# Weighting gathered rows on ScalarE, tile by tile, in a graph layer with residual and layer norm

## The chip, the cores and the metric

One Trainium2 chip, and of it one core. The metric is device time in microseconds (us) of one execution, the median of several; lower is better.

## The reference, cut to what matters

100,000 nodes with 128 features, 50,000 edges sorted by destination, 64 features per edge, four heads (H) of 32 features (F).

```
h = x @ W_node                       # as 4 heads of 32
e = edge_attr @ W_edge
score = s_src[src] + s_dst[dst] + s_edge        # each a dot product with a part of attn
score = leaky_relu(score, 0.2)
alpha = segment_softmax(score, dst)
agg = segment_sum(alpha[..., None] * h[src], dst)
out = layernorm(x + agg / max(degree, 1))
```

Nearly all nodes need only their own layer norm. Those that are the destination of an edge also get the weighted mean of their messages.

## The kernel before, in words

The edges are cut into 391 tiles of 128 (one edge per partition), and 23 tiles (GT) make a group; there are 17 groups. One round handles two groups at a time: the projections and the softmax of group i, and the sums of group i - 1. Rounds 1 to 14 are a hardware loop whose body is two rounds; rounds 0, 15, 16 and 17 stand outside. A round has 23 steps s. Each engine runs its own instruction list, and semaphores order them.

- GpSimd issues two indirect DMAs per tile, which gather the rows of x of the 128 sources (xs) and of the 128 destinations (xd), L368. The gather of tile t of group i may start when that tile of group i - 2 has left its buffer (z_full). After the 782 gathers it issues 391 indirect scatters (L387), each of 128 finished rows to the output.
- TensorE, in the first 12 steps (s = 0 to 11, AS = 12) of a round, turns two tiles' gathered rows and edge features for the step after (turn_in L424 and L425, turn_edges L437) and multiplies them with the weights (project, L447 to L452). In all 23 steps it sums one tile of the group before (add_up, L472 and L474): a 128 x 128 matrix that says which edges share a destination, times the messages hb, plus the same for the carry (prev) of the tile before. spread_dst (L461) prepares that matrix. From s = 12 on it also does the small transposes of the softmax (softmax_turn, L479 to L498) and six transposes per step that only keep it busy (L504). At the end of a round it turns the next round's first tiles.
- ScalarE, in the first 12 steps, copies the turned rows and edge features out of PSUM (copy_turned, L576 xT and L580 eT) and the projected rows h with their scores to hb (copy_h, L586). It takes the square root for the layer norm (L546), two exponentials at s = 15 (L610, L611), and normalizes 51 node rows a round, 40 of them in s = 12 to 22 and the rest in the first three steps of the next round (L550), after which it issues their store.
- VectorE makes the statistics of the layer norm (L916) in the first 11 steps, the softmax of group i in the steps 12 to 22 (softmax, steps -1 to 10), and in every step the carry (L870), the matrix same (L860), the normalized sum zb (L880) and the residual sum (z_plus, L887). Its softmax copies the weights from PSUM to wgt, and in softmax steps 6 to 10 (s = 18 to 22) multiplies all 23 tiles of hb by them in five instructions (messages, L850). The last of these lets TensorE start the sums of this group in the next round.
- SyncE issues the plain loads and stores: nodes, edge features, and z_dram, where the sums of edge tiles (zb) wait for their own layer norm. These rows are loaded again (L312), normalized and scattered in the rounds from 15 on.

Of the kernel before, what the change touches and what calls it, by code (L numbers as in the profile page):

```python
# [1 line left out]

# [9 lines left out]
P = 128  # L26
# [5 lines left out]
def gnn_residual_layernorm(nc, x, src, dst, edge_attr, w_node, w_edge, attn, out):  # L32
# [32 lines left out]
    with ExitStack() as ctx:  # L65
# [78 lines left out]
        r_dloc = sb("r_dloc", [1, HR, GT + 1])  # L144
        r_den = sb("r_den", [1, HR, GT + 1])
        r_din = sb("r_din", [1, HR, GT])
        wgt = sb("wgt", [P, HR, GT])
        fac = [sb(f"fac{b}", [P, HR, GT]) for b in range(2)]
        den = sb("den", [P, HR, GT])
        rec = sb("rec", [P, H, GT])  # L150
# [43 lines left out]
        prev_full = sem("prev_full")  # L194
        sum_full = sem("sum_full")
        msg_full = sem("msg_full")
        z_mul = sem("z_mul")
        z_full = sem("z_full")
        z_out = [sem(f"z_out{b}") for b in range(2)]
# [199 lines left out]
        def _(pe):  # L399
# [64 lines left out]
            def add_up(i, par, t):  # L464
                k = i * GT + t
                b = (par * GT + t) % 2
                pe.wait_ge(same_full, k + 1)
                if t == 0:
                    pe.wait_ge(msg_full, i + 1)
                else:  # L470
                    pe.wait_ge(z_mul, k - 1)
                pe.matmul(sums[b][:, 0:D], same[b][:, 0, :], hb[par][:, t, 0:D], start=True, stop=False)  # L472
                pe.wait_ge(prev_full, k + 1)
                pe.matmul(sums[b][:, 0:D], same[b][:, 1, :], prev[b][:], start=False, stop=True).then_inc(sum_full, 1)  # L474
# [67 lines left out]
        @block.scalar  # L542
        def _(act):
            def std_of(n, cols, parts=P):
                act.wait_ge(var_full, n + 1)
                act.activation(st_std[0:parts, 0:cols], st_var[0:parts, 0:cols], ACT.Sqrt, scale=1.0 / D,  # L546
                               bias=eps_t[0:parts, :]).then_inc(std_full, 1)

            def norm(row, r, parts=P):
                return act.activation(row, row, ACT.Identity, scale=rstd[0:parts, r:r + 1],  # L550
                                      bias=nbias[0:parts, r:r + 1])


            std_of(0, TR, TP)
            act.wait_ge(rstd_full, 1)
            for r in range(TR):
                last = norm(xn[1][0:TP, r, :], r, TP)
            last.then_inc(x_norm, 1)
            act.wait_ge(x_norm, 1)
            act.dma_start(out_rest, xn[1][0:TP, 0:TR, :]).then_inc(rest_out, 16)  # L560

            def norm_batch(i, par, nodes, rows, first, last):
                for r in range(first, last):
                    ins = norm(xn[par][:, r, :], r)
                    if not nodes:
                        ins.then_inc(z_norm, 1)
                if nodes and last == rows:
                    ins.then_inc(x_norm, 1)
                    act.wait_ge(x_norm, i + 2)
                    act.dma_start(out_nodes[:, bass.ds(i * XR, XR), :], xn[par][:]).then_inc(x_out[par], 16)  # L570

            def copy_turned(i, m):
                k, b = i * AS + m, m % 2
                n = min(2, GT - 2 * m)
                act.wait_ge(turned_full, k + 1)
                act.activation(xT[b][:].rearrange("p (w u e) -> p w u e", w=2, u=2)[:, :, 0:n, :],  # L576
                               turned[b][:].rearrange("p (w u e) -> p w u e", w=2, u=2)[:, :, 0:n, :],
                               ACT.Copy).then_inc(xT_full, 1)
                act.wait_ge(eturned_full, k + 1)
                act.activation(eT[b][0:n * DE, :], hs_ps[b][0:n * DE, 3 * P:4 * P], ACT.Copy).then_inc(eT_full, 1)  # L580

            def copy_h(i, par, m):
                k, b = i * AS + m, m % 2
                n = min(2, GT - 2 * m)
                act.wait_ge(hs_full, k + 1)
                act.activation(hb[par][:, 2 * m:2 * m + n, :].rearrange("p t c -> p (t c)"),  # L586
                               hs_ps[b][:, 0:n * HW], ACT.Copy).then_inc(h_full, 1)

            over = 3

            def norm_part(i, par, nodes, k):
                rows, parts = (XR if nodes else ZT), GT - AS + over
                norm_batch(i, par, nodes, rows, rows * k // parts, rows * (k + 1) // parts)

            def round_(i, par, uses, edges=True, nodes=True, more=True, before=True, nodes_before=True):


                rows = XR if nodes else ZT
                for s in range(GT):
                    if edges and s < AS:  # L600
                        if s + 1 < AS:
                            copy_turned(i, s + 1)
                        copy_h(i, par, s)
                    if s == AS - 1:
                        std_of(i + 1, rows)
                    if s == AS:
                        act.wait_ge(rstd_full, i + 2)
                    if edges and s == AS + 3:
                        act.wait_ge(arg_full, i + 1)
                        act.activation(s_exp[:], s_arg[:], ACT.Exp).then_inc(exp_full, 1)  # L610
                        act.activation(c_fac[:], s_max[:, 0:1], ACT.Exp, scale=-1.0, bias=c_max[:]).then_inc(exp_full, 1)  # L611
                    if s == GT - 1 and more:
                        copy_turned(i + 1, 0)
                    if s >= AS:
                        norm_part(i, par, nodes, s - AS)
                    elif s < over and before:
                        norm_part(i - 1, 1 - par, nodes_before, GT - AS + s)

            copy_turned(0, 0)
            round_(0, 0, 0, before=False)  # L620
            in_pairs(act, 1, NX, round_)
            round_(NG - 2, 1, 0, nodes=False)
            round_(NG - 1, 0, 0, nodes=False, more=False, nodes_before=False)
            round_(NG, 1, 0, edges=False, nodes=False, more=False, nodes_before=False)
            for k in range(over):
                norm_part(NG, 1, False, GT - AS + k)
            for q in range(3, NZ):
                rows = min(ZT, ET - q * ZT)
                std_of(NX + q + 1, rows)
                act.wait_ge(rstd_full, NX + q + 2)  # L630
                norm_batch(NX + q, (NX + q) % 2, False, rows, 0, rows)
# [3 lines left out]
        def _(dve):  # L635
# [119 lines left out]
            def softmax(i, par, step, beside):  # L755
# [52 lines left out]
                elif step == 5:  # L808
# [2 lines left out]
                                         stage[0:1, 2 * RR:3 * RR].rearrange("o (h t) -> o h t", h=HR)))  # L811
                    fork(dve.tensor_copy(r_wfac[:, :, 1:GT + 1],
                                         stage[0:1, 3 * RR:4 * RR].rearrange("o (h t) -> o h t", h=HR)))
                    fork(dve.tensor_copy(wgt[:].rearrange("p h t -> p (h t)"), stage[:, 0:RR]))
                    after(Chain.n - 1)
                    fork(dve.tensor_tensor_scan(r_den[:].rearrange("o h t -> o (h t)"),
                                                r_wfac[:].rearrange("o h t -> o (h t)"),
# [5 lines left out]
                elif step == 6:  # L823
                    dve.wait_ge(stage_pe, n + 5)
                    fork(dve.tensor_tensor(c_den[:], stage[0:RR, 0:1], c_fac[:], ALU.mult))
                    beside()
                    after(Chain.n)
                    dve.scalar_tensor_tensor(s_dtot[:], s_first[:], c_den[:], s_den[:], ALU.mult,
                                             ALU.add).then_inc(stage_dve, 1)
                    dve.tensor_copy(dst_now[par][:], dst2[:, bass.ds(i * GT, GT), :]).then_inc(dst_ready, 1)  # L830
                    messages(par, step)
                elif step == 7:
                    dve.wait_ge(stage_pe, n + 6)

                    fork(dve.tensor_scalar(den[:].rearrange("p h t -> p (h t)"), stage[:, 0:RR], 0.5, None, ALU.max))
                    beside()
                    after(Chain.n)
                    fork(dve.tensor_tensor(rec[:], den[:, 0:H, :], den[:, H:HR, :].to_broadcast([P, H, GT]), ALU.mult))
                    messages(par, step)
                    after(Chain.n)  # L840
                    fork(dve.reciprocal(nrm[par][:], rec[:]))
                else:
                    beside()
                    messages(par, step)

            def messages(par, step):

                a, b = [GT * w // 16 for w in (0, 4, 5, 9, 13, 16)][step - 6:step - 4]
                msg = hb[par][:, a:b, 0:D].rearrange("p t (h f) -> p t h f", h=H)
                ins = dve.tensor_tensor(msg, msg, wgt[:, 0:H, a:b].rearrange("p h t -> p t h").unsqueeze(3)  # L850
                                        .to_broadcast([P, b - a, H, F]), ALU.mult)
                if b == GT:
                    ins.then_inc(msg_full, 1)

            def match(i, par, t):

# [129 lines left out]
```

## Time and profile before

| | |
|---|---|
| median of 3 runs | 1520.34 us (1515.47 to 1521.26) |
| span of the profiled execution, its own time on the page | 1515.8 us |
| instructions | 23879 |
| TensorE busy | 851.9 us, 56% |
| VectorE busy | 842.9 us, 56% |
| ScalarE busy | 745.5 us, 49% |
| GpSimd busy | 1150.8 us, 76% |
| mean granted TensorE clock | 0.795 of 2.4 GHz |

PE is TensorE's matrix multiply, PEld its weight load, DVE VectorE, ACT ScalarE, POOL GpSimd, SP SyncE. Busy time does not count an engine's issuing of instructions. "idle ... <- X" names what ended an engine's idle time. A releaser named "issue" means that the engine waited for nothing that the profile shows. L368 is line 368 of the kernel before. Times are from the start of the span unless said otherwise.

### The profile page before, as it was taken

The numbers are of one execution on the slowest core, as the hardware profiler recorded it, in microseconds if no ns is written. First come the engines' busy times: TensorE is split into PE (matmuls) and PEld (weight loads), VectorE is DVE, ScalarE is ACT, GpSimd is POOL, SyncE is SP. The second block draws the span as 40 slices with busy tenths as digits, with TensorE's granted clock in tenths as the row PEclk, the third lists the DMA queues.
The fourth block names the chain that finished last, engine by engine and source line by source line (L and its number), as shares of the span: only waits on it lengthen the run. The fifth ranks groups of instructions, "written<-read, shape, count | busy, mean of one in ns | idle before, by whom it ended". The sixth has DMA issues, their size and how long they took to land.

```text
span 1515.8 us, 23879 instructions
## 1 busy us (share of the span) xinstructions
PE 851.9 (56%) x6238; PEld 794.0 (52%) x6238; DVE 842.9 (56%) x3618; ACT 745.5 (49%) x1882; POOL 1150.8 (76%) x1185
## 2 busy tenths in 40 slices
PE   3768689769778877877888788884240000000000
PEld 3758678768778777876877787783230000000000
DVE  6058588777776875876877768855352202112100
ACT  3267466566655764765756647545044043042220
POOL 6777777777777777777777777777777777777776
PEclk9999999998998998999999979978565555555555
DMA  7266846747638558377377395532433414414211
GB/s 229 73 184 228 289 101 239 252 124 252 206 133 289 136 201 287 93 248 254 115 257 218 125 275 177 153 90 80 120 105 98 119 44 120 119 42 120 79 41 38
DMA packets 196778, 240.72 MB, mean 159 GB/s; under 512 B 70656, under 2 KB 173916, under 8 KB 192630
## 3 DMA queue, kind: packets, MB, share of 16 engines
q1 hardware_dynamic: 156865, 116.99, 26.2%
q0 software_dynamic: 37536, 71.50, 15.9%
q10 hardware_dynamic: 2277, 51.20, 8.4%
q14 instruction: 75, 0.61, 0.1%
q8 instruction: 25, 0.41, 0.1%
HBM read 142.61 MB, written 102.45 MB: 162 GB/s over the span
## 4 chain that ended last, share of the span: by engine, by line
DVE 20%; POOL 19%; PE 17%; ACT 12%; DMA 12%; issue 12%; SPq 7%; POOLq 1%; DVEq 0%; ACTq 0%
ACT xn L550 10%; POOL out_dram L387 8%; DMA xd<-in_x_dram,now 6%; POOL xs L368 6%; POOL xd L368 5%; SPq L294 4%; DMA xn<-z_dram 4%; DVE st L960 3%; PE hs_ps L447 3%; DVE same L860 3%; PE hs_ps L450 2%; PE sums L474 2%; PE sums L472 2%; DVE prev L870 2%; DVE zb L880 2%
## 5 line engine op out<-in xcount | busy, mean ns | idle before, releaser
L368 POOL DMA_INDIRECT xs<-in_x_dram,now x391 | 383.8, 982 | 122.4 <-issue 102.1
L368 POOL DMA_INDIRECT xd<-in_x_dram,now x391 | 384.0, 982 | 119.1 <-issue 115.8
L550 ACT ACTIVATE xn<-xn,nbias,rstd 128x128 f32<-128x128 f32 (+1 forms) x1176 | 463.8, 483 | 19.8 <-DVE nbias L679 19.8
L387 POOL DMA_INDIRECT out_dram<-xn,put_now x391 | 381.6, 976 | 119.1 <-issue 88.9
L474 PE MATMUL sums<-prev,same 128*128 128x128 f32 x782 | 176.8, 311 | 92.4 <-DVE prev L870 92.4
L870 DVE TENSOR_TENSOR prev<-sums,fac 128x128 f32<-128x128 f32 x391 | 110.6, 283 | 201.1 <-PE sums L474 182.1
L916 DVE BATCH_NORM_STATS2 st<-xn 128x6 f32<-128x128 f32 x903 | 192.1, 280 | 25.6 <-DMA xn<-z_dram 13.4
L576 ACT ACTIVATE xT<-turned 128x512 f32<-128x512 f32 x204 | 118.1, 579 | 170.9 <-PE turned L425 162.6
L474 PEld LDWEIGHTS sums<-prev,same 128*128 128x128 f32 x782 | 131.6, 211 | 111.2 <-DVE prev L870 110.5
L472 PE MATMUL sums<-hb,same 128*128 128x128 f32 x782 | 168.7, 301 | 0.1
L424 PE MATMUL turned<-ident,xs 128*128 128x128 f32 x391 | 114.9, 315 | 90.9 <-issue 75.3
L860 DVE TENSOR_TENSOR same<-dst_ps,dst_now 128x256 f32<-128x256 f32 x391 | 162.4, 415 | 1.6 <-PE dst_ps L461 0.2
L546 ACT ACTIVATE st_std<-st_var,eps_t 128x51 f32<-128x51 f32 (+3 forms) x25 | 8.3, 334 | 312.3 <-DVE st_var L673 312.1
L504 PE MATMUL turned<-ident 128*128 128x128 f32 x1122 | 161.3, 283 | 0.0
L586 ACT ACTIVATE hb<-hs_ps 128x264 f32<-128x264 f32 x204 | 78.5, 385 | 154.9 <-PE hs_ps L452 152.4
L447 PE MATMUL hs_ps<-w_all,xT 128*128 128x132 f32 x782 | 146.1, 315 | 7.0 <-ACT eT L580 7.0
L504 PEld LDWEIGHTS turned<-ident 128*128 128x128 f32 x1122 | 133.9, 147 | 1.1
L472 PEld LDWEIGHTS sums<-hb,same 128*128 128x128 f32 x782 | 131.8, 211 | 0.9 <-DVE same L860 0.3
L447 PEld LDWEIGHTS hs_ps<-w_all,xT 128*128 128x128 f32 x782 | 124.4, 224 | 9.3 <-ACT xT L576 7.8
L450 PEld LDWEIGHTS hs_ps<-w_dst,xT 128*128 128x128 f32 x782 | 123.1, 222 | 0.0
L424 PEld LDWEIGHTS turned<-ident,xs 128*128 128x128 f32 x391 | 72.1, 184 | 95.7 <-issue 83.3
L461 PE MATMUL dst_ps<-ident,dst_now 128*128 128x128 f32 x391 | 119.3, 305 | 1.2 <-DVE same L860 1.2
(137 smaller groups left out, 1345.8 us busy)
## 6 DMA issues: line engine op xcount, KB each, us to landing
xn<-in_x_dram SPq DMA_DIRECT2D x15, 3264.0 KB
out_dram<-xn ACTq DMA_DIRECT2D x15, 3264.0 KB, 13.1
z_dram<-zb SPq DMA_DIRECT2D x17, 1472.0 KB
xn<-z_dram SPq DMA_DIRECT2D x25, 768.0 KB, 8.2
ef<-in_edge_attr_dram SPq DMA_DIRECT2D x16, 736.0 KB
xs<-in_x_dram,now POOLq DMA_INDIRECT x391, 2.9
xd<-in_x_dram,now POOLq DMA_INDIRECT x391, 2.8
out_dram<-xn,put_now POOLq DMA_INDIRECT x391
```

Source lines behind the costliest of these rows:

```text
L368: nc.gpsimd.indirect_dma_start(rows[par][:, t, :], None, x, bass.IndirectOffsetOnAxis(ap=now[par][:, k, t:t + 1], axis=0)).then_inc(got[pa ...
L387: nc.gpsimd.indirect_dma_start(out, bass.IndirectOffsetOnAxis(ap=put_now[par][:, t:t + 1], axis=0), xn[par][:, t, :], None, bounds_check=N ...
L424: pe.transpose(turned[b][:, u * P:(u + 1) * P], xs[par][:, t, :], ident[:])
L447: pe.matmul(hs_ps[b][:, u * HW:(u + 1) * HW], xT[b][:, u * P:(u + 1) * P], w_all[:], start=(u == 0), stop=False, skip_group_check=True)
L450: pe.matmul(hs_ps[b][:, u * HW + D:(u + 1) * HW], xT[b][:, (2 + u) * P:(3 + u) * P], w_dst[:], start=False, stop=False, skip_group_check=True)
L472: pe.matmul(sums[b][:, 0:D], same[b][:, 0, :], hb[par][:, t, 0:D], start=True, stop=False)
L474: pe.matmul(sums[b][:, 0:D], same[b][:, 1, :], prev[b][:], start=False, stop=True).then_inc(sum_full, 1)
L504: pe.transpose(turned[0][:, 0:P], ident[:], ident[:])
L550: return act.activation(row, row, ACT.Identity, scale=rstd[0:parts, r:r + 1], bias=nbias[0:parts, r:r + 1])
L860: dve.tensor_tensor(same[b][:], dst_ps[:, 0:P].unsqueeze(1).to_broadcast([P, 2, P]), dst_now[par][:, t, :].unsqueeze(2) .to_broadcast([P, ...
L870: dve.tensor_tensor(prev[b][:].rearrange("p (h f) -> p h f", h=H), sums[1 - b][:, 0:D].rearrange("p (h f) -> p h f", h=H), fac[par][:, 0:H ...
L916: ins = dve.bn_stats(st[:, r, :], xn[par][:, r, :])
```

## The change

ScalarE now multiplies hb by the weights. For each tile it issues one instruction per head, a copy of 32 columns with a per-partition scale, so four per tile. Tile 0 of a group is multiplied at the end of the round that made its weights; tile s + 1 at the start of step s of the next round, ahead of that step's other work on ScalarE. The weights are read a round later than they are made, so wgt has two buffers. VectorE's five multiplies are gone; it waits for its own copy of the weights to end and then signals wgt_full. TensorE waits for msg_full once per tile instead of once per group.

```
-        wgt = sb("wgt", [P, HR, GT])
+        wgt = [sb(f"wgt{b}", [P, HR, GT]) for b in range(2)]
...
+        wgt_full = sem("wgt_full")
...
                 pe.wait_ge(same_full, k + 1)
-                if t == 0:
-                    pe.wait_ge(msg_full, i + 1)
-                else:
+                pe.wait_ge(msg_full, k + 1)
+                if t:
                     pe.wait_ge(z_mul, k - 1)
...
+            def message(i, par, t):
+
+                if t == 0:
+                    act.wait_ge(wgt_full, i + 1)
+                for h in range(H):
+                    part = hb[par][:, t, h * F:(h + 1) * F]
+                    ins = act.activation(part, part, ACT.Copy, scale=wgt[par][:, h, t:t + 1])
+                ins.then_inc(msg_full, 1)
...
                 for s in range(GT):
+                    if before and s + 1 < GT:
+                        message(i - 1, 1 - par, s + 1)
                     if edges and s < AS:
...
+                if edges:
+                    message(i, par, 0)
...
-                    fork(dve.tensor_copy(wgt[:].rearrange("p h t -> p (h t)"), stage[:, 0:RR]))
+                    link(dve.tensor_copy(wgt[par][:].rearrange("p h t -> p (h t)"), stage[:, 0:RR]))
+                    dve.sem_inc(wgt_full, 1)
...
-                    messages(par, step)
...
-            def messages(par, step):
-
-                a, b = [GT * w // 16 for w in (0, 4, 5, 9, 13, 16)][step - 6:step - 4]
-                msg = hb[par][:, a:b, 0:D].rearrange("p t (h f) -> p t h f", h=H)
-                ins = dve.tensor_tensor(msg, msg, wgt[:, 0:H, a:b].rearrange("p h t -> p t h").unsqueeze(3)
-                                        .to_broadcast([P, b - a, H, F]), ALU.mult)
-                if b == GT:
-                    ins.then_inc(msg_full, 1)
```

## Rows read from the trace of the kernel before

**Rows 1.** Costliest groups of the page: busy us, mean ns | idle before, releaser

```profile
L368 POOL DMA_INDIRECT xs<-in_x_dram,now x391 | 383.8, 982 | 122.4 <-issue 102.1
...
L387 POOL DMA_INDIRECT out_dram<-xn,put_now x391 | 381.6, 976 | 119.1 <-issue 88.9
```

**Rows 2.** Waits, whole span: us in total, times, longest

```profile
ACT xT L576 <- PE turned L425: 162.6, 76, 6.7
```

**Rows 3.** Timeline of GpSimd, last gather and last scatter: start, duration, instruction

```profile
1010.57 0.94 POOL L368 DMA_INDIRECT xd<-in_x_dram,now  x1 [0.30 <-issue]
...
1511.23 0.97 POOL L387 DMA_INDIRECT out_dram<-xn,put_now  x1 [0.30 <-issue]
```

**Rows 4.** Timeline of ScalarE, end of round 8 and start of round 9

```profile
548.01 0.28 ACT L586 ACTIVATE hb<-hs_ps 128x132 f32<-128x132 f32 x1 [0.83 <-PE hs_ps L452]
...
550.73 3.95 ACT L550 ACTIVATE xn<-xn,nbias,rstd 128x128 f32<-128x128 f32 x10 [0.79 <-DVE nbias L679]
...
556.48 0.31 ACT L610 ACTIVATE s_exp<-s_arg 115x128 f32<-115x128 f32 x1 [0.51 <-DVE s_arg L800]
...
556.88 10.10 ACT L550 ACTIVATE xn<-xn,nbias,rstd 128x128 f32<-128x128 f32 x26
570.25 0.60 ACT L576 ACTIVATE xT<-turned 128x512 f32<-128x512 f32 x1 [3.27 <-PE turned L425]
570.74 0.27 ACT L580 ACTIVATE eT<-hs_ps 128x128 f32<-128x128 f32 x1
570.90 1.64 ACT L550 ACTIVATE xn<-xn,nbias,rstd 128x128 f32<-128x128 f32 x4
```

**Rows 5.** Timeline of ScalarE in round 10: first copy, fifth and sixth copy of h

```profile
635.10 0.60 ACT L576 ACTIVATE xT<-turned 128x512 f32<-128x512 f32 x1 [3.77 <-PE turned L425]
...
647.59 0.39 ACT L586 ACTIVATE hb<-hs_ps 128x264 f32<-128x264 f32 x1 [0.85 <-PE hs_ps L452]
...
649.76 0.39 ACT L586 ACTIVATE hb<-hs_ps 128x264 f32<-128x264 f32 x1 [0.74 <-PE hs_ps L452]
```

**Rows 6.** Groups by shape, and VectorE's multiplies by tile (min/median/max ns)

```profile
L550 ACT ACTIVATE xn<-xn,nbias,rstd 128x128 f32<-128x128 f32 x1156 | 456.0, 483 | 19.2 <-DVE nbias L679 19.2
...
L611 ACT ACTIVATE c_fac<-s_max,c_max 115x1 f32<-115x1 f32 x17 | 4.7, 279 | 0.0
...
L850 DVE TENSOR_TENSOR hb<-hb,wgt x85: 410/818/953, 97.2 to 1041.9; 128x640 f32<-128x640 f32 x51, 128x256 f32<-128x256 f32 x17, 128x768 f32<-128x768 f32 x17
```

**Rows 7.** Windows: length, busy PE, PEld, DVE, ACT, POOL; granted clock, DMA share, GB/s

```profile
548.00:570.00 22.00, 17.11 (x135) 15.12 (x136) 20.87 (x81) 17.64 (x42) 17.12 (x17) 1.00 0.22 61
217.00:226.00 9.00, 6.73 (x37) 6.49 (x38) 4.32 (x19) 4.81 (x14) 6.80 (x8) 0.73 0.90 235
590.00:612.00 22.00, 17.77 (x92) 17.77 (x93) 9.69 (x46) 5.27 (x14) 16.77 (x18) 0.61 0.65 236
```

**Rows 8.** Timeline of VectorE at the start of round 9

```profile
573.56 0.29 DVE L870 TENSOR_TENSOR prev<-sums,fac 128x128 f32<-128x128 f32 x1 [2.80 <-issue]
```

**Rows 9.** Gathers by tile (min/median/max ns), and the timeline around VectorE's multiplies

```profile
L368 POOL DMA_INDIRECT xs<-in_x_dram,now x391: 940/944/1604, 5.7 to 1009.3; - x196
...
561.54 0.82 DVE L850 TENSOR_TENSOR hb<-hb,wgt 128x640 f32<-128x640 f32 x1
561.57 1.60 POOL L368 DMA_INDIRECT xs<-in_x_dram,now  x1 [0.30 <-DVE zb L887]
...
567.59 1.50 POOL L368 DMA_INDIRECT xs<-in_x_dram,now  x1 [0.30 <-DVE zb L887]
```

**Rows 10.** Timeline: ScalarE's first copy of round 1, VectorE's last sum of round 15

```profile
103.52 0.57 ACT L576 ACTIVATE xT<-turned 128x512 f32<-128x512 f32 x1
...
983.91 0.29 DVE L887 TENSOR_TENSOR zb<-zb,xd 128x128 f32<-128x128 f32 x1
```

**Rows 11.** Timeline: the last sum of round 17, and the load that needs it

```profile
1119.07 0.29 DVE L887 TENSOR_TENSOR zb<-zb,xd 128x128 f32<-128x128 f32 x1
...
1131.82 6.95 SPq L312 DMA_DIRECT2D xn<-z_dram  x4
```

More of the change, by code:

```diff
@@ L838, in softmax @@
                     fork(dve.tensor_tensor(rec[:], den[:, 0:H, :], den[:, H:HR, :].to_broadcast([P, H, GT]), ALU.mult))
-                    messages(par, step)
                     after(Chain.n)
@@ L843, in softmax @@
                     beside()
-                    messages(par, step)
-            def messages(par, step):
-                a, b = [GT * w // 16 for w in (0, 4, 5, 9, 13, 16)][step - 6:step - 4]
-                msg = hb[par][:, a:b, 0:D].rearrange("p t (h f) -> p t h f", h=H)
-                ins = dve.tensor_tensor(msg, msg, wgt[:, 0:H, a:b].rearrange("p h t -> p t h").unsqueeze(3)
-                                        .to_broadcast([P, b - a, H, F]), ALU.mult)
-                if b == GT:
-                    ins.then_inc(msg_full, 1)
             def match(i, par, t):
```

## The prediction, made before the result was known

> **What bounds the kernel now.** I read the page's groups first. GpSimd issues every row gather and every row scatter: 782 gathers and 391 scatters of 0.98 us each with 0.3 us between them [rows 1], and that idle time is its own issuing, not another engine. The sum is 1173 x 1.28 = 1501 us of the 1515.8 us span. The timeline of GpSimd says the same: gathers up to 1010.57, scatters up to 1511.23 with no hole between [rows 3]. So GpSimd is the bound, at 59.15 us a round (46 gathers), while the list of waits shows ScalarE idle behind TensorE [rows 2]. What matters is whether the edited engine stays below 59.15 us a round; the reader is to see how much room a round has.
>
> The ScalarE timeline gives it. After the last copy of h (548.01) come 10 normalizations, a table load with two exponentials, 26 normalizations until 566.98, then 3.27 us of waiting, and the next round's first copy at 570.25 [rows 4]: 22.2 us, of which VectorE is busy 20.87 in 22 [rows 7]. So the softmax half of a round is VectorE's. In the other half ScalarE needs 12.5 us from the first copy (635.10) to the fifth copy of h (647.59), then each step takes 2.17 us (to 649.76) [rows 5], which is TensorE's work; seven more, the last about 1 us shorter, make 14.3. A round that waits for nothing is 22.2 + 12.5 + 14.3 = 49 us; the missing 10 us are waits for gathers. That is the cushion.
>
> **The change, part by part.** Removed: five VectorE multiplies a round, 0.82 us at the median [rows 6], about 3.8 us. Their gain can't be taken: VectorE's half is handed to ScalarE (below).
>
> Added: 23 x 4 = 92 ScalarE multiplies a round, 128x32 with a per-partition scale. None is in the trace. A one-column instruction with one per-partition operand takes 0.279 us, a 128-column one with two takes 0.483 us [rows 6], and 26 of the latter take 10.10 us, so they start 0.385 us apart, 0.10 less than they last [rows 4]. Linear in columns, 32 take 0.33 us; the lower end is 0.279. With the same overlap they start 0.18 to 0.23 us apart; I take 0.21, 0.84 us per tile, 19.3 us a round. The ends move a round by about 2 us either way. The far bound is the 0.385 us of the 128-column row itself: 15 groups of four on the path (below) x 4 x 0.175 is 10.5 us a round, 157 us in all; I don't take it, since the row has four times the columns and one operand more.
>
> The Trainium skill, "ScalarE: Activation LUTs", rules for kernel authors, speaks against the change: multiplies belong on VectorE, and one should budget about 0.3 us per ACTIVATE plus 0.83 ns an element. By that budget 92 multiplies would cost 30 us a round; the overlap in this trace makes it less.
>
> Which of the 23 groups lie on a path? From h's last copy:
> - Message 13 fits into the 0.79 us wait for the scales [rows 4]. Messages 14 to 16 (2.5 us) stand ahead of the exponentials, whose 0.51 us wait goes: 10.5 us instead of 8.5. Six more (17 to 22) lie among the 26 normalizations; message 22 is done at 24.5 us. TensorE then needs its sum, its filling transposes and the turn of the next tiles, 2.1 us. The next first copy comes at 26.6 us instead of 22.2: VectorE's 22 is replaced by ScalarE's 26.6.
> - The first message of the new round follows the last four normalizations. TensorE's first sum used to find it done; now it waits until 3.1 us into the round, and behind it stand that round's edge turn and projection. Messages 1 to 5 also stand ahead of copies. Five groups (4.2 us) and 0.5 us of waiting move the fifth copy of h from 12.5 to about 17.1 us.
> - After that a step of ScalarE is a copy of h, a message and two copies of turned tiles, which start 0.49 and 0.16 us before what follows them [rows 4]: with 0.3 and 0.84 that is 1.8 us of 2.17: messages 6 to 12 are hidden under TensorE, and would cost 0.84 us each if TensorE were faster. 14.3 us as before.
>
> An even round is then 26.6 + 17.1 + 14.3 = 58.0 us. VectorE starts each odd round with 2.80 us of issue idle where the loop jumps back [rows 8]. It now falls together with the wait for message 0, adding 0.5 us, and a later hiccup about 1: 59.4 us. Mean 58.7. Two more terms: ScalarE's loop doubles in instructions and its 3.27 us of cover shrinks to 0.7, so its own jump may show the same 2.8 us (range 0 to 2.8) every second round, 1.2 a round over 15. And TensorE: its granted clock is 1.00 in the softmax half, 0.73 after the start of one odd round, and 0.61 in the stretch after a 4 us stall for gathers [rows 7], which is 1.2 GHz most of the time; there a step takes twice as long. Such stretches vanished in the 10 us cushion; now they count, my estimate 1.0 a round. Sum 60.9 us.
>
> Other parts: the second weight buffer costs nothing; making VectorE wait for its own weight copy adds 0.1 us in a half where it has 5 us to spare. No DMA moves, but ScalarE's store of the normalized nodes is issued behind three or four messages, about 3 us later; its successor load has over 20 us.
>
> **From a round to the end.** The last gathers need the 23rd row of round 14, made at the end of round 15 (983.91); round 1 starts at 103.52 [rows 10]. New: 103.5 + 15 x 60.9 = 1017.0, plus 0.5 for that row and 2.5 for the last two gathers, 1020.0 against 1011.5 now: +8.5 us. Every us of a round is 15 us here. The last rounds hide theirs: the last row of z is made at 1119.07 and the loads that need it start at 1131.82 behind the scatters [rows 11]; this round grows by about 12 us, delaying one load by some 6 us whose scatter is over 30 us away. Span 1515.8 + 8.5 = 1524.3. The median of the runs shown is 4.5 us over this profile's span: 1529 us.
>
> **Rivals.**
> - *GpSimd stays the bound and runs faster* (other side). Gathers beside the removed multiplies are stretched: 1.60 and 1.50 us against a median of 0.944 [rows 9], 1.2 us a round, some 20 us in 17; all excess over the median is 782 x 0.038 = 30 us. If a round of ScalarE stays under 59.8 us the kernel is faster, and under about 58.7 it is POOL's alone: 1520 - 21 = 1499 us. For it: my bare sum is 58.7. Against: nothing then may be late. Chance 0.28. The Trainium skill, "SBUF — State Buffer" (two separate sides), says that a VectorE instruction with two SBUF inputs holds a port pair that a GpSimd operation reading SBUF needs, until it ends. The stretched rows agree.
> - *Even:* gain and delay cancel, round at 59.8 to 60.8 us: 1520. Chance 0.24.
> - *ScalarE sets the pace just above*, as summed: 60.8 to about 65 us, 1529 (1523 to 1590). Chance 0.36.
> - *No overlap between the short multiplies*: 15 groups on the path x 4 x 0.096 = +5.8 us a round: +87 us, 1616. The overlap of the long ones speaks against. Chance 0.06.
> - *TensorE falls to 1.2 GHz for the first half of most rounds*, because it waits for messages at the round's start: seven steps of 4.3 us for 2.17, +15 a round for the 1.0 above, about 1740 us. The clock of 1.00 through the softmax half, where it waits too, speaks against. Chance 0.06.
>
> **The numbers.** 0.5% (7.6 us) is about what can be told from no change. The likeliest case gives 1529. Faster 0.28, same 0.24, slower 0.48. The range takes in the faster case's 1498 and goes to 1590 (a round of 65 us, both ends of the message's price and a full jump); what is left out is the last two rivals and the edges.
>
> **What would show it.** The multiplies start 0.21 us apart (0.18 or 0.385: the term is off). The next round's first copy comes 26.6 us after h's last copy, the fifth copy of h 17 us after that. GpSimd shows waits for z in the gathers, tens of us in all, and ends them at about 1020. Its longest gathers are gone or fewer. If instead its list holds only its own issue, the faster rival is right. A ScalarE idle at odd rounds labelled issue confirms its jump. I am wrong if copies and messages block each other in steps that I call TensorE's, or if the granted clock drops in rounds that no gather stalls.

## The result, and the profile after

The changed kernel takes 1537.53 us (1531.64 to 1547.82, four runs) against 1520.8 before: a ratio of 1.0132, 95% interval 1.0087 to 1.0178. The forecast was 1529 us, in a range of 1498 to 1590. The profiled execution has a span of 1540.3 us, 24.5 more than the profile before. The four executions are wider apart than those of before, and the two longer ones have the lower mean clock: 1531.64 and 1532.99 us at 0.791 and 0.784, 1542.07 and 1547.82 at 0.771 and 0.773. One execution of the experiments below, 1526.01 us of e2_first, lies more than 1.5% above the fastest of its kernel and is left out of its ratio.

First the groups of the page and the waits of the changed kernel that answer to [rows 1], [rows 2] and [rows 6]. The line of the gathers is now L355, of the normalizations L536, of the new multiplies L581. Message t stands for the four multiplies of tile t.

```profile
L355 POOL DMA_INDIRECT xs<-in_x_dram,now x391 | 372.3, 952 | 170.9 <-issue 103.3
L536 ACT ACTIVATE xn<-xn,nbias,rstd 128x128 f32<-128x128 f32 (+1 forms) x1176 | 476.3, 480 | 6.4 <-DVE nbias L678 6.4
L374 POOL DMA_INDIRECT out_dram<-xn,put_now x391 | 380.6, 973 | 119.1 <-issue 88.3
L581 ACT ACTIVATE hb<-hb,wgt 128x32 f32<-128x32 f32 x1564 | 366.6, 308 | 8.2 <-ACT xn L536 8.2
```

```profile
POOL xs L355 <- DVE zb L875: 64.0, 61, 2.2
PE sums L458 <- ACT hb L581: 38.7, 17, 4.0
ACT xT L562 <- PE turned L412: 19.5, 24, 2.4
```

Two things happened at once. The gathers got shorter (952 ns for 982), and GpSimd now waits for z (idle before xs is 170.9 us for 122.4). ScalarE hardly waits for the turned tiles any more, 19.5 us for 162.6: it now paces the softmax half of the round. TensorE waits 17 times for a message, in the loop once a round and for the first message of the group.

The timeline of ScalarE shows round 10 from its first copy to the next round's [rows 4, 5].

```profile
656.62 0.60 ACT L562 ACTIVATE xT<-turned 128x512 f32<-128x512 f32 x1 [0.48 <-PE turned L412]
...
658.81 1.79 ACT L581 ACTIVATE hb<-hb,wgt 128x32 f32<-128x32 f32 x8
...
662.48 0.39 ACT L572 ACTIVATE hb<-hs_ps 128x264 f32<-128x264 f32 x1 [1.24 <-PE hs_ps L439]
...
666.67 0.39 ACT L572 ACTIVATE hb<-hs_ps 128x264 f32<-128x264 f32 x1 [1.16 <-PE hs_ps L439]
...
677.12 0.39 ACT L572 ACTIVATE hb<-hs_ps 128x264 f32<-128x264 f32 x1 [0.29 <-PE hs_ps L439]
...
679.29 0.39 ACT L572 ACTIVATE hb<-hs_ps 128x264 f32<-128x264 f32 x1 [0.30 <-PE hs_ps L439]
...
691.28 0.28 ACT L572 ACTIVATE hb<-hs_ps 128x132 f32<-128x132 f32 x1
...
717.89 0.60 ACT L562 ACTIVATE xT<-turned 128x512 f32<-128x512 f32 x1 [0.48 <-PE turned L412]
```

From h's last copy to the next first copy it is 717.89 - 691.28 = 26.6 us, as summed. From the first copy to the fifth copy of h it is 20.5 us, not 17.1. The first copies of h are 4.19 us apart and end waits for TensorE (1.24 and 1.16 us); later ones are 2.17 apart. The round takes 61.3 us.

Why the first steps take 4.2 us stands in the windows of the same round [rows 7]: length, busy PE, PEld, DVE, ACT and POOL, granted clock, DMA share, GB/s.

```profile
656.60:660.00 3.40, 0.93 (x7) 0.65 (x7) 1.81 (x9) 3.38 (x12) 2.69 (x3) 1.00 0.63 181
660.00:674.00 14.00, 14.00 (x72) 14.00 (x73) 7.13 (x33) 10.27 (x35) 9.44 (x10) 0.54 0.82 207
674.00:691.00 17.00, 17.00 (x154) 16.88 (x154) 14.45 (x69) 14.81 (x58) 11.49 (x12) 0.98 0.89 350
```

TensorE is busy 0.93 us of the round's first 3.4, and then 14.0 of 14.0 at a clock of 0.54, which is 1.2 GHz nearly all the time. The row of TensorE that ends the quiet stretch:

```profile
659.90 0.46 PE L458 MATMUL sums<-hb,same 128*128 128x128 f32 x2 [2.47 <-ACT hb L581]
```

It waited 2.47 us for message 0. Each of the 14 rounds in the loop takes 61.3 to 62.1 us but the last, 63.7; round 15 takes 63.2. Last, the end of the gathers [rows 3, 10]: the last z of round 15, the last gather and the last scatter.

```profile
1029.34 0.29 DVE L875 TENSOR_TENSOR zb<-zb,xd 128x128 f32<-128x128 f32 x1
...
1036.03 0.94 POOL L355 DMA_INDIRECT xd<-in_x_dram,now  x1 [0.30 <-issue]
...
1535.72 0.97 POOL L374 DMA_INDIRECT out_dram<-xn,put_now  x1 [0.30 <-issue]
```

The gathers end 25.5 us later than before (1010.57), the scatters 24.5 later. So all of the loss is there before the scatters, which take the same 500 us.

### The profile page after: what moved, and what is told of

It is laid out like the page before. It is cut to its first block, busy times and chain, and to the rows that moved or that the text cites. A ratio compares the mean times of both kernels' runs of the same rounds, so it can differ in the third digit from the quotient of the medians.

```text
span 1540.3 us, 25396 instructions
## 1 busy us (share of the span) xinstructions
PE 905.8 (59%) x6238; PEld 836.8 (54%) x6238; DVE 798.5 (52%) x3533; ACT 1055.6 (69%) x3446; POOL 1126.7 (73%) x1185
## 3 DMA queue, kind: packets, MB, share of 16 engines
q1 hardware_dynamic: 156865, 116.99, 25.5%
## 4 chain that ended last, share of the span: by engine, by line
PE 41%; ACT 24%; issue 8%; DVE 8%; SPq 7%; POOL 6%; DMA 6%; POOLq 0%; ACTq 0%; DVEq 0%
ACT xn L536 13%; PE hs_ps L434 7%; POOL out_dram L374 6%; PE sums L458 6%; ACT hb L581 6%; PE hs_ps L437 5%; PE sums L460 5%; PE turned L490 4%; SPq L281 4%; DMA xn<-z_dram 4%; PE turned L411 3%; DVE st L948 3%; PE hs_ps L439 3%; PE turned L412 3%; PE dst_ps L448 2%
## 5 line engine op out<-in xcount | busy, mean ns | idle before, releaser
L355 POOL DMA_INDIRECT xs<-in_x_dram,now x391 | 372.3, 952 | 170.9 <-issue 103.3
L536 ACT ACTIVATE xn<-xn,nbias,rstd 128x128 f32<-128x128 f32 (+1 forms) x1176 | 476.3, 480 | 6.4 <-DVE nbias L678 6.4
L355 POOL DMA_INDIRECT xd<-in_x_dram,now x391 | 372.4, 952 | 119.2 <-issue 110.3
L581 ACT ACTIVATE hb<-hb,wgt 128x32 f32<-128x32 f32 x1564 | 366.6, 308 | 8.2 <-ACT xn L536 8.2
L458 PE MATMUL sums<-hb,same 128*128 128x128 f32 x782 | 185.0, 323 | 127.0 <-issue 71.5
L904 DVE BATCH_NORM_STATS2 st<-xn 128x6 f32<-128x128 f32 x903 | 191.4, 278 | 19.5 <-DMA xn<-z_dram 13.8
L460 PE MATMUL sums<-prev,same 128*128 128x128 f32 x782 | 175.8, 312 | 24.7 <-DVE prev L858 24.5
L848 DVE TENSOR_TENSOR same<-dst_ps,dst_now 128x256 f32<-128x256 f32 x391 | 162.6, 416 | 33.6 <-PE dst_ps L448 33.6
L434 PE MATMUL hs_ps<-w_all,xT 128*128 128x132 f32 x782 | 155.5, 331 | 7.0 <-ACT eT L566 7.0
L434 PEld LDWEIGHTS hs_ps<-w_all,xT 128*128 128x128 f32 x782 | 133.4, 238 | 9.4 <-ACT xT L562 7.3
L437 PEld LDWEIGHTS hs_ps<-w_dst,xT 128*128 128x128 f32 x782 | 136.0, 243 | 0.0
L411 PE MATMUL turned<-ident,xs 128*128 128x128 f32 x391 | 122.6, 332 | 12.7 <-issue 5.6
L562 ACT ACTIVATE xT<-turned 128x512 f32<-128x512 f32 x204 | 114.8, 563 | 20.3 <-PE turned L412 19.5
L437 PE MATMUL hs_ps<-w_dst,xT 128*128 128x4 f32 x782 | 123.7, 262 | 0.0
```

The lines of the kernel that those rows point to most:

```text
L355: nc.gpsimd.indirect_dma_start(rows[par][:, t, :], None, x, bass.IndirectOffsetOnAxis(ap=now[par][:, k, t:t + 1], axis=0)).then_inc(got[pa ...
L411: pe.transpose(turned[b][:, u * P:(u + 1) * P], xs[par][:, t, :], ident[:])
L434: pe.matmul(hs_ps[b][:, u * HW:(u + 1) * HW], xT[b][:, u * P:(u + 1) * P], w_all[:], start=(u == 0), stop=False, skip_group_check=True)
L437: pe.matmul(hs_ps[b][:, u * HW + D:(u + 1) * HW], xT[b][:, (2 + u) * P:(3 + u) * P], w_dst[:], start=False, stop=False, skip_group_check=True)
L581: ins = act.activation(part, part, ACT.Copy, scale=wgt[par][:, h, t:t + 1])
L848: dve.tensor_tensor(same[b][:], dst_ps[:, 0:P].unsqueeze(1).to_broadcast([P, 2, P]), dst_now[par][:, t, :].unsqueeze(2) .to_broadcast([P, ...
```

## The experiments

Two theories at the start. A: the round is the predicted 58 us, plus 3.4 us of half clock that the wait for message 0 brings. B: ScalarE's work as such fills 61.4 us, and the clock is an effect. Beside them stood the prediction's rival that VectorE's multiplies stretch the gathers. All comparisons are with runs of the kernel before on the same chip, 1518.1 us.

**Filling the wait (e1_fill).** TensorE does 18 more transposes ahead of its second pair of tiles, so that it works for 2.1 us of the time in which it would wait.

```
+                for _ in range(fill):            # 18 at step 0 of each round
+                    pe.transpose(turned[b][:, 0:P], ident[:], ident[:])
                 for u, t in enumerate(tiles):
```

> The changed kernel, with 18 filling transposes that TensorE does at the start of each round while it would wait for message 0 (into a bank that it may write then, and done before ScalarE comes to that copy). ScalarE's work and order are unchanged. Theory A (the round of 61.4 us is the predicted 58 us plus 3.4 us because TensorE runs the first steps of every round at 1.2 GHz after its 2.5 us wait for message 0): the granted clock stays at 1.00 at the round's start, the fifth copy of h comes about 17 us after the first copy instead of 20.5, a round is 58 to 59 us and the kernel 1498 to 1510 us. Theory B (ScalarE's own work and the waits make the 61.4 us, the clock is an effect): the fifth copy stays at 20.5 us, the kernel at about 1537 us.

Measured 1551.91 us, ratio 1.0228 (1.0192 to 1.0265): slower than the change, which neither theory expected. The timeline of TensorE splits it in two. At the start of even round 10 the filling follows at once, at the start of odd round 11, where the loop jumps back, it doesn't:

```profile
666.83 2.13 PE L411 MATMUL turned<-ident 128*128 128x128 f32 x18
...
729.03 3.29 PE L411 MATMUL turned<-ident 128*128 128x128 f32 x18 [3.91 <-issue]
```

In the profile round 10 has the forecast length: first copy 666.63, fifth copy of h 683.98 (17.4 us), next first copy 724.75, so 58.1 us; rounds 4 and 12 are as long. Round 11 takes 64.8: 3.91 us of idle time, then filling that stands in the way of the turned tiles. Rounds 2, 6, 8 and 14 take 59.8, 62.9, 64.7 and 61.1. So the run bears A out in rounds 4, 10 and 12, but by its time it decides nothing.

**Filling in even rounds only (e5_fill_even).**

> The changed kernel with the 18 filling transposes at the start of even rounds only. In the run with them in all rounds, the even rounds with an undisturbed clock took 58.1 us, and the odd ones got longer because TensorE first idled 3.9 us at the loop's jump and only then filled. Theory A (half clock after the wait for message 0 costs 3.4 us a round): even rounds 58.1 us, odd ones as in the changed kernel, 61.5, mean 59.8; against 61.7 that is 28 us in 15 rounds: about 1509 us. Theory B (the clock costs nothing, the gain in even rounds is borrowed from the odd ones): 1537 us. If the longer loop body alone makes TensorE idle at the odd start, odd rounds go above 62 us and the sum lands between.

Measured 1523.07 us, ratio 1.0025 (1.0006 to 1.0044), 14 us under the change and 14 over what A said. Windows at the start of rounds 8 and 12, both even, and round 13, odd:

```profile
525.60:546.00 20.40, 18.10 (x130) 16.66 (x130) 11.53 (x53) 17.84 (x61) 15.04 (x17) 0.88 0.93 275
775.60:796.00 20.40, 18.01 (x150) 16.46 (x150) 13.33 (x60) 18.88 (x66) 15.39 (x17) 1.00 0.93 275
...
833.70:856.00 22.30, 16.19 (x121) 14.65 (x120) 12.29 (x56) 18.15 (x62) 14.46 (x16) 0.92 0.80 238
```

Round 12, at clock 1.00, takes 58.1 us (775.59 to 833.72 in the timeline); rounds 2, 4, 6 and 14 are as long to 0.1 us. Round 8, at 0.88, takes 61.0, and so does round 10. Just before its clock fell, TensorE waited 1.15 us, for a message that stands behind ScalarE's issue of a store and ends at 540.52 (the profile names no releaser). But it waited just as long at the same place of round 12, and there the clock held:

```profile
540.62 0.50 PE L460 MATMUL sums<-hb,same 128*128 128x128 f32 x2 [1.15 <-issue]
...
790.58 0.46 PE L460 MATMUL sums<-hb,same 128*128 128x128 f32 x2 [1.15 <-issue]
```

The odd rounds of the loop take 61.1 to 65.2. B is out: with ScalarE's list unchanged, rounds fell by 3.2 us where the clock held. What keeps the kernel above A's forecast stands in two places of the profile: rounds 8 and 10 lost the clock (6 us together), and rounds 7, 9 and 11 took 62.7 to 65.2 instead of 61.3 (8 us), with TensorE idle for 4.0 to 5.7 us at the loop's jump. The expectation had named the second; but TensorE idled for 4.0 and 4.2 us in rounds 5 and 13 too, which took 61.1 and 61.3.

**Message 0 first (e2_first).** The order on ScalarE only:

```
+                    if s == GT - 1 and edges:
+                        message(i, par, 0)
                     if s == GT - 1 and more:
                         copy_turned(i + 1, 0)
...
-                if edges:
-                    message(i, par, 0)
```

> The changed kernel, with message 0 moved ahead of the first copy of the next round and the last four normalizations, so TensorE does not wait 2.5 us for it. Theory A: no half clock at the round's start, the round falls to about 58 us (first copy 0.4 us later, fifth copy of h 16 to 17 us behind it), the kernel 1498 to 1510 us. Theory B: ScalarE has the same work, so only the 0.5 us wait at the first copy of h goes: round 61, kernel about 1530 us.

Measured 1504.33 us, ratio 0.9897 (0.987 to 0.9924): faster than the kernel before, 33 us under the change, and as A said. The six executions are far apart, 1493.13 to 1526.01 us; the profiled one, 1494.69, is among the fastest, so its rounds are shorter than those of the median. In its round 12 TensorE goes from the turned tiles into the sum without a wait, the window of the next 17.4 us has a clock of 1.00, and the fifth copy of h comes 15.8 us after the first. Round 12 takes 803.49 - 746.62 = 56.9 us; rounds 4 and 14, where the clock fell later on, take 59.7, and odd ones about 59.3. Timeline of TensorE, window, and timeline of ScalarE in round 12:

```profile
746.89 0.27 PE L412 MATMUL turned<-ident,xd 128*128 128x128 f32 x1
747.00 0.39 PE L458 MATMUL sums<-hb,same 128*128 128x128 f32 x2
```

```profile
746.60:764.00 17.40, 14.88 (x118) 12.93 (x117) 11.69 (x53) 16.79 (x58) 13.13 (x15) 1.00 1.01 290
```

```profile
746.62 0.59 ACT L562 ACTIVATE xT<-turned 128x512 f32<-128x512 f32 x1
...
762.40 0.39 ACT L572 ACTIVATE hb<-hs_ps 128x264 f32<-128x264 f32 x1
...
803.49 0.57 ACT L562 ACTIVATE xT<-turned 128x512 f32<-128x512 f32 x1
```

**Fewer multiplies, in two places (e6_hidden, e7_open).** The same 21 multiplies a round are left out, once in tiles 6 to 12 and once in 14 to 20.

```
-                for h in range(H):
+                for h in range(H - 1 if 6 <= t <= 12 else 0, H):    # e7: 14 <= t <= 20
```

> The changed kernel with only one of the four heads multiplied in tiles 6 to 12 of each group: 21 multiplies, 4.4 us of ScalarE's time a round, left out where the prediction calls them hidden under TensorE. Theory A: no change, 1530 to 1540 us, rounds of 61.4. Theory B (ScalarE's occupancy as a whole sets the round): 4.4 us a round less, the kernel at GpSimd's floor of about 1496 us.

> The same 21 multiplies left out, but in tiles 14 to 20, in the half where ScalarE paces. Theory A: 4.4 us a round less, from 61.4 to about 57; the second half 22.2 us instead of 26.6; the kernel at GpSimd's floor, 1496 to 1503 us. A rival (VectorE's or TensorE's softmax chain is what fills the 26.6 us): no change, about 1537 us.

Measured 1540.95 us, ratio 1.0144 (1.0116 to 1.0171), for the hidden ones, and 1493.91 us, ratio 0.9846 (0.9831 to 0.9861), for the open ones. The first is the changed kernel's time, the second GpSimd's floor (e3_none below). With the hidden ones left out, ScalarE's timeline runs 655.89 to 717.20, 61.3 us. With the open ones left out, it shows the second half of round 11:

```profile
707.83 0.28 ACT L572 ACTIVATE hb<-hs_ps 128x132 f32<-128x132 f32 x1
...
729.98 0.60 ACT L562 ACTIVATE xT<-turned 128x512 f32<-128x512 f32 x1 [0.48 <-PE turned L412]
```

22.15 us, 4.5 less than the 26.6 of the change, for 21 x 0.21 = 4.4 us left out. Both come within 2 us of the ranges that A gave, and the rival is out. The half clock is still there in e7_open's round 12, whose fifth copy of h comes after 20.5 us, but it costs nothing that can be seen: the round takes 57.8 us, which is what GpSimd needs for its 46 gathers.

**GpSimd's floor and what stretches the gathers (e3_none, e4_psum, e8_sbuf).** e3 leaves the weights out altogether. e4 lets VectorE read them from PSUM, where they must outlive the softmax's other small transposes, so they get columns of their own, and the multiplies start one step later, four instead of five. VectorE's copy of the weights to SBUF goes. e8 has the order of the multiplies, but keeps the copy and reads it in SBUF.

```
-                    pe.transpose(stage[:, 0:RR], s_exp[:], ident[0:RR, 0:RR])
+                    pe.transpose(stage[:, 3 * RR:4 * RR], s_exp[:], ident[0:RR, 0:RR])
...
-                    pe.transpose(stage[0:1, 3 * RR:4 * RR], c_wfac[:], ...)
+                    pe.transpose(stage[0:1, 0:RR], c_wfac[:], ...)
...
-                a, b = [GT * w // 16 for w in (0, 4, 5, 9, 13, 16)][step - 6:step - 4]
+                if step == 6:
+                    return
+                a, b = [0, 5, 11, 17, GT][step - 7:step - 5]
+                wgt = stage[:, 3 * RR:4 * RR].rearrange("p (h t) -> p h t", h=HR)   # not in e8
```

> The kernel before without any multiplication by the weights, on no engine (the sums are then unweighted). It shows GpSimd's floor. If the multiplies on VectorE stretch the gathers that run beside them (the rival of the prediction), the mean gather falls from 982 ns to about 950 and the time from 1520 to about 1500 us. If the stretch comes from other instructions, the mean stays near 980 ns and the time at 1520 us.

> The kernel before, with VectorE's multiplies reading the weights from PSUM, where TensorE leaves them, instead of from a copy in SBUF (four multiplies a round instead of five, one copy less). If a VectorE instruction stretches a gather only when both its inputs are in SBUF, the mean gather falls to about 950 ns and the time to about 1500 us, with VectorE still doing all the work. If it is the mere writing or length of these instructions, the gathers beside them stay at 1.2 to 1.6 us and the time at 1515 to 1520 us.

> Control for the run with the weights in PSUM: the kernel before with the same four multiplies in the same steps (tiles 0, 5, 11 and 17 on), but with the weights read from their copy in SBUF. If two inputs in SBUF are what stretches the gathers, the mean gather is about 980 ns again and the time 1515 to 1520 us; if it was the new order of the multiplies, gathers at 950 ns and 1496 us.

| kernel | median us | ratio (95%) | mean gather xs, ns |
|---|---|---|---|
| e3_none | 1495.95 | 0.986 (0.9845 to 0.9875) | 954 |
| e4_psum | 1495.51 | 0.9859 (0.9845 to 0.9874) | 952 |
| e8_sbuf | 1514.35 | 0.9975 (0.9967 to 0.9984) | 980 |

Timelines of VectorE and GpSimd, the last two multiplies of one round; first e4, whose gathers last what they always last, then e8 [rows 9]:

```profile
554.86 0.95 DVE L852 TENSOR_TENSOR hb<-hb,stage 128x768 f32<-128x768 f32 x1
556.45 0.95 DVE L852 TENSOR_TENSOR hb<-hb,stage 128x768 f32<-128x768 f32 x1
...
556.06 0.94 POOL L368 DMA_INDIRECT xs<-in_x_dram,now  x1 [0.30 <-issue]
```

```profile
567.29 0.95 DVE L852 TENSOR_TENSOR hb<-hb,wgt 128x768 f32<-128x768 f32 x1
568.89 0.95 DVE L852 TENSOR_TENSOR hb<-hb,wgt 128x768 f32<-128x768 f32 x1
...
567.59 1.47 POOL L368 DMA_INDIRECT xd<-in_x_dram,now  x1 [0.30 <-issue]
569.36 1.29 POOL L368 DMA_INDIRECT xs<-in_x_dram,now  x1 [0.30 <-issue]
```

The multiplies have the same shape, length and steps; where one input lies differs (and the one copy a round that goes with it), and with it 19 us. Over the whole run, 95 gathers overlap a multiply in e4 and last 0.95 us on the mean, 79 do in e8 and last 1.21 us: that is 21 of the 27 us by which e8's gathers exceed their median in all. e4 is the best here of the kernels that leave nothing out, as fast as one without the multiplies, and VectorE still does them. The Trainium skill, "SBUF — State Buffer" (two separate sides), says that a VectorE instruction with two SBUF inputs locks a port pair against a GpSimd operation that reads SBUF. By that rule one input in PSUM sets it free, and the traces agree: 952 against 980 ns. That issuing a gather reads SBUF is not shown by a run of its own.

## Why the prediction held, and where it missed

- **GpSimd is the bound before, at 59.15 us a round: right.** e3 and e4 end at 1496 us with rounds whose other engines still wait.
- **ScalarE takes over, 0.21 us per multiply, starts 0.10 us before the last ends: right.** 308 ns each by the trace; eight of them last 1.79 us, so (1.79 - 0.31) / 7 = 0.21 us apart. The rival without overlap is out.
- **26.6 us for the softmax half: right to a tenth** in all rounds of the loop but the last (27.4). e7 shows that each multiply there costs its full price, e6 that those of tiles 6 to 12 cost nothing.
- **The clock's term, 1.0 us a round: the step that missed.** It measures 3.2 us against e5's even rounds and 3.4 against the forecast: the fifth copy of h comes after 20.5 us, not 17.1. The rest of that sum was right where the clock held: 17.4 us in e1's and e5's even rounds, 58.1 us a round against the summed 58.0. I saw the wait for message 0, put 0.5 us on it, counted the clock only behind stalls for gathers, and called the half clock unlikely because TensorE also waits in the softmax half at a clock of 1.00 [rows 7]. The sign of being wrong that the prediction named, a clock that drops in rounds that no gather stalls, is there in all 14 rounds of the loop. That the wait brings it there is shown: filled or taken away, the clock holds at the start of even rounds. Why it does so there and not elsewhere is open. The length of the wait does not decide it: the same 2.47 us in e7_open's round 4 leave a clock of 0.88 over the next 14 us, and 2.05 us in the kernel before, at the start of round 9, leave 1.00:

```profile
278.41 0.46 PE L458 MATMUL sums<-hb,same 128*128 128x128 f32 x2 [2.47 <-ACT hb L581]
278.41:292.41 14.00, 12.45 (x89) 11.49 (x90) 8.43 (x38) 12.04 (x43) 10.65 (x12) 0.88 0.93 242
...
573.90 0.49 PE L474 MATMUL sums<-prev,same 128*128 128x128 f32 x2 [2.05 <-DVE prev L870]
573.90:587.90 14.00, 13.28 (x118) 13.02 (x119) 11.44 (x54) 10.15 (x28) 10.65 (x12) 1.00 1.10 315
```

- **The rival of the half clock was right in its place and wrong in its price.** It came in all 14 rounds of the loop, for 10 to 17 us, but cost 3.4 us instead of 15. ScalarE needs 2.9 to 4.0 us for each of these steps itself (e5's round 12, clock 1.00), so a TensorE step of 4.2 us adds at most 1.3, and from the fifth step on the clock is back.
- **ScalarE's own idle time at the loop's jump, 1.2 us a round: wrong, it is 0.** In round 11, an odd one, its list runs on without a gap. VectorE's jump is there as before (2.92 us in round 11), but odd rounds are only 0.3 us longer than even ones on the mean, not 1.4: it falls into the wait for message 0.
- **From the round to the end.** The round was forecast at 60.9 and is (1029.1 - 103.1) / 15 = 61.7 us by the first copies. The missed clock (+2.4) and the missing jumps (-1.2 and -0.6) partly cancel, so that the round came out nearer than its parts. The last gather starts 6.7 us after the last z; summed were 3 us to its end. GpSimd has no gap but its 0.3 us between gathers there, so it is behind by its own pace. What the last two rounds grew by is hidden under the scatters, as forecast. The total is nearer still, by luck: the span is 1540.3 us where 1524.3 was summed, 16 us off, but 4.5 us were added for the median to lie above the profiled span, and it lies 2.8 below it.
- **GpSimd's relief: a right mechanism in the rival that did not win.** It is worth 22 us (e3), all of it lost again, since a round of 61.7 us exceeds what GpSimd needs. It takes 57.8 us for 46 gathers of 0.952 + 0.305.

## What to carry to other kernels

When work is moved to an engine that waits a lot, add it up by place, not in total: here 21 short multiplies cost 4.5 us a round in one half and nothing in the other. Then look at which engine waits for the first result of the moved work: here a single wait of 2.5 us on TensorE cost more than its length, as the clock fell behind it, and issuing that one result 3 us earlier turned a loss of 1.3% into a gain of 1.0%. And when a queue of indirect DMAs is the bound, look at the duration of the issuing instructions against their median before anything else: what stretched them was an operand's place, and with it in PSUM the kernel takes 1.4% less with no work moved to another engine (0.25% of it by the new order of the multiplies, as e8 shows).

## What was not expected of the hardware

- TensorE's idle time at the loop's jump is mostly 0.36 us in the kernel before and after, but 3.6 to 4.6 us at all six jumps of e1_fill, where 36 transposes were added to the loop's body, and 4.0 to 5.7 us at five of six in e5_fill_even, with 18 added. A queue of the kind "instruction" goes with it (packets, MB, share of 16 engines; changed kernel, e1_fill, e5_fill_even):

```profile
q8 instruction: 16, 0.26, 0.1%
...
q8 instruction: 70, 1.15, 0.3%
...
q8 instruction: 61, 1.00, 0.3%
```

  Two rounds of the changed kernel (656 to 780 us) have no packet of q8, two of e1_fill (666 to 791 us) have 10. The kernel before has one such jump, with 5.26 us in round 5; its q8 moves 9 packets from 331 to 455 us and none from 570 to 690. So the long idle times of TensorE go with the loading of instructions. That its list had grown past what stays loaded is a guess, as no run tests it. VectorE has 2.7 to 3.6 us at the jump in these kernels, but for one of 4.2, and ScalarE has none in the changed kernel even with 184 instructions more. Why those two differ is open.
- After TensorE's wait, 1.2 GHz stayed for about 14 us with TensorE busy all the time (14.00 of 14.00 us), and ended while the same kind of steps went on. In round 15, behind a wait of 2.27 us, the clock is 0.95 over the next 14 us.
